# Audio tower on one core: given stores from two queues, turnings as transposes, token rows by two queues, palette hats in halves

## The chip, the cores and the metric

The program runs on one core of one Trainium2 chip. The metric is the device time of one execution in microseconds; the time before is the median of three runs. A row of the profile is an execution of the same program taken by the hardware profiler.

## What is computed

The input x is 64 sequences of 750 frames with 16 features, all float32. Nine stages follow one another, each but the first as `h = h + stage(layernorm(h))`:

```
h = tokens(x)             # patches of 16 frames, stride 8 -> T=92 rows, @ W.T + b, normalised: (64, 92, 64)
h = h + L0_attn(LN(h))    # fast weights: 8 heads of 32 a sequence position, a delta-rule recurrence
h = h + L0_ffn(LN(h)); h = h + L1_attn(LN(h)); h = h + L1_ffn(LN(h))
h = h + L2_attn(LN(h)); h = h + L2_ffn(LN(h))
h = h + L3_attn(LN(h))    # palette attention
h = h + L3_ffn(LN(h))
```

The palette attention, cut to what matters here (4 branches, 15 keys a token and branch, a 16 x 16 palette):

```
I, P = rope(x @ Wi), rope(x @ Wp)
topk_idx = top_k(causal(I P^T * scale), 15)         # per token and branch
P_n = l2n(P[topk_idx])                              # gathered unit keys
rel = concat(P_n P_n^T, I_n . P_n, delta)           # 15 + 2 numbers a key
hid = silu-like(rel @ W1 + b1); z = tanh(hid' @ Wc + bc); mix = hid' @ Wm + bm
w = softmax(mix)
V = sum_k w * bilinear(palette, z)                  # bilinear = product of two "hats" max(0, 1 - |place - site|)
y = mean over branches of V @ Wo
```

## The kernel before

Each stage is a function with a block of one program per engine; semaphores order the engines, and every engine works through its own program in the order in which the code is written. There is no scheduler: the order of rows on an engine is the order of the code. SyncE (SP) issues most transfers. The functions that the diff touches:

- **tokens** (from L115). The rows of x stand in 16 groups (NG) of G = 4 sequences. SP loads a group into one of two buffers; PE (L153 to L155) makes three matmuls a sequence, two over the rows and one for the bias, 12 a group; ACT copies the group's PSUM bank to h. PE, SP and ACT run a counted loop of eight turns with two groups in each. PE waits for the end of its own group before it gives SP the buffer back.
- **fw_given** (from L253), the inputs of the fast weights, one sequence s of 64 after the other. PE projects (L338), ACT computes exponentials (`features`) and copies the value fields into `made` (L372), DVE makes the key and query fields (L400 is its first write to `made`), and SP stores all five fields of the sequence, 92 x 5 x 256 floats, in one transfer (L307) and beta in another (L308). There are two `made` buffers; `made_out` counts 32 for a sequence, and ACT (L371) and DVE (L399) wait for it before they write a buffer again.
- **fw_solve** (from L421), 16 batches of 23 blocks each for two sides h = 0, 1. PE's program for a batch is: turn the keys (L621), gram products (L636, L651), turn `fs_gs` (L662) and beta (L668); after ACT and DVE have inverted, `back` turns `fs_tp` (L681), and products follow (L697 and others). The turnings L662 and L681 are plain matmuls against the identity. Side h = 0 and side h = 1, and the halves of each, lie in different rows and columns of the array: L662 has 32 rows in and 46 columns out at column 0 or 64; L681 has 46 rows in and 32 columns out at one of four positions. A plain float32 matmul leaves two MATMUL records in the trace, a transpose one.
- **palette_attention** (from L2607), 64 sequences, software-pipelined: while one sequence's relative features and hidden layer run, the hats of the one before are formed. DVE writes `hat = place - site` (L3120, two buffers of 2 x 736 columns) and counts `away`; ACT takes the absolute value (L2943) and `relu(1 - .)` (L2947); DVE multiplies one half by the shares that PE has turned into PSUM (`turn_shares` L2810, `weigh` L3139); the products follow. In `activations` ACT runs the absolute value behind superblock 0 of the hidden layer and the relu behind superblock 1 (L2920 is the hidden layer's activation). Later in the sequence's turn `keep` copies 12 PSUM tiles of gathered rows (`take_rows` L2910) for the next sequence; between the copies j = 8 and 9 it copies the next sequence's turned input (`take_xT` L2895), from which PE projects (`project` L2707).

## Time and profile before

| | us |
|---|---|
| median of three runs | 7759.69 (7758.46 to 7765.02) |
| profiled execution | 7767.54 |
| its span | 7765.8 |

| engine | busy us | share of the span | instructions |
|---|---|---|---|
| PE, matmul | 5823.1 | 75% | 88298 |
| PE, weight load | 3997.2 | 51% | 88298 |
| DVE | 4759.2 | 61% | 10371 |
| ACT | 2861.9 | 37% | 5138 |
| POOL | 58.2 | 1% | 100 |

Busy time is that of an engine's own records; matmuls overlap one another and are modelled at their ends. The stages do not overlap much: tokens fill the first 77 us, fw_given lies in 172 to 500 us, fw_solve in 525 to 1870, palette attention in 4357 to 7350. The granted TensorE clock, as a share of full speed, is in the stage rows below.

### The profile page before, as it was taken

What the parts mean: (1) busy time and instruction counts of PE and PEld (TensorE: products, weight loads), DVE (VectorE), ACT (ScalarE), POOL (GpSimd) and SP (SyncE); (2) the same over time, 40 slices, a digit from 0 to 9 for tenths busy, and PEclk for the clock granted to TensorE, in tenths of its full rate; (3) what the DMA queues carried; (4) which work ended last, traced back from release to release, by engine and by line L of the source; (5) the groups of instructions that cost most, each with busy time, mean ns of one, the idle gap of its engine ahead of it and who ended that gap; (6) DMA issues with size and microseconds to landing.
All of it is one profiled execution on the core that took longest, in us unless ns stands there. A gap on an engine that the chain in (4) does not pass through costs nothing. (4 is left out here: it accounts for less than half of the span.)

```text
span 7765.8 us, 203822 instructions
## 1 busy us (share of the span) xinstructions
PE 5823.1 (75%) x88298; PEld 3997.2 (51%) x88298; DVE 4759.2 (61%) x10371; ACT 2861.9 (37%) x5138; POOL 58.2 (1%) x100
## 2 busy tenths in 40 slices
PE   3657777776578886357668588888888888888798
PEld 3236655665568885244224244444445444444476
DVE  4873232231897886655888666666666666666643
ACT  1433322322000001214663355444545445455444
POOL 0000000000000000000000000000000000000000
PEclk9775555555789897668779799999999999999899
DMA  0221111111111000100000000000000000000000
GB/s 26 94 86 36 45 35 39 46 29 41 58 38 38 15 16 8 55 16 2 1 3 2 9 2 2 2 2 2 2 2 2 2 2 2 2 2 2 11 1 9
DMA packets 136245, 152.77 MB, mean 20 GB/s; under 512 B 31079, under 2 KB 116255, under 8 KB 135199
## 3 DMA queue, kind: packets, MB, share of 16 engines
q1 hardware_dynamic: 133968, 137.44, 6.3%
q8 instruction: 716, 11.73, 0.6%
q10 hardware_dynamic: 1359, 1.95, 0.1%
q14 instruction: 202, 1.65, 0.1%
HBM read 77.05 MB, written 62.50 MB: 18 GB/s over the span
## 5 line engine op out<-in xcount | busy, mean ns | idle before, releaser
L2742 PE MATMUL ps<-pal_onehot,pal_gram 128*92 128x465 f32 (+1 forms) x1536 | 783.8, 593 | 81.1 <-DVE pal_onehot L3154 80.7
L2910 ACT ACTIVATE pal_rext<-ps 92x465 f32<-92x465 f32 (+1 forms) x768 | 424.5, 553 | 705.6 <-PE ps L2742 705.6
L3154 DVE TENSOR_SCALAR pal_onehot<-ps,pal_key_sb 92x465 f32<-92x465 f32 (+1 forms) x768 | 520.6, 690 | 235.1 <-PE ps L2734 234.5
L2762 PE MATMUL ps<-pal_rel,pal_w_sb 128*128 128x450 f32 (+1 forms) x768 | 445.7, 665 | 186.9 <-DVE pal_rel L3102 186.9
L2752 PEld LDWEIGHTS ps<-pal_onehot,pal_rext 128*51 128x51 f32 x15872 | 442.4, 137 | 227.5 <-issue 101.6
L2752 PE MATMUL ps<-pal_onehot,pal_rext 128*51 128x45 f32 x15872 | 483.4, 227 | 59.6 <-ACT pal_rext L2910 37.3
L862 DVE TENSOR_TENSOR fs_share<-ps,fs_mask 128x384 f32<-128x384 f32 x64 | 30.1, 534 | 704.9 <-PE ps L651 704.9
L1074 PE MATMUL ps<-fr_terms,ident 123*123 123x192 f32 x2304 | 433.3, 352 | 0.0
L1078 PE MATMUL ps<-fr_terms,ident 123*123 123x192 f32 (+1 forms) x1560 | 336.3, 376 | 123.2 <-DVE fr_terms L1194 122.9
L1074 PEld LDWEIGHTS ps<-fr_terms,ident 123*123 123x123 f32 x2304 | 426.7, 206 | 0.0
L2920 ACT ACTIVATE pal_act<-ps,pal_b1s 128x450 f32<-128x450 f32 (+1 forms) x384 | 249.0, 648 | 481.1 <-PE ps L2762 479.1
L2742 PEld LDWEIGHTS ps<-pal_onehot,pal_gram 128*92 128x92 f32 x1536 | 217.1, 165 | 390.3 <-DVE pal_onehot L3154 370.6
L1078 PEld LDWEIGHTS ps<-fr_terms,ident 123*123 123x123 f32 x1560 | 316.1, 223 | 143.0 <-DVE fr_terms L1194 143.0
L1127 ACT ACTIVATE fr_he<-fr_hx 123x96 f32<-123x96 f32 x128 | 36.1, 282 | 926.5 <-DVE fr_hx L1161 926.5
L3102 DVE TENSOR_TENSOR pal_rel<-ps,pal_own_sb 128x450 f32<-128x450 f32 (+1 forms) x384 | 244.5, 637 | 202.0 <-PE ps L2752 202.0
L2734 PE MATMUL ps<-pal_spread,pal_rows 128*92 128x465 bf16 (+1 forms) x768 | 280.8, 379 | 60.8 <-DVE pal_spread L3148 60.8
L1960 PE MATMUL ps<-pair_diff,pair_mlp_sb 128*32 128x368 f32 x1472 | 210.0, 629 | 134.0 <-ACT pair_diff L2040 133.7
L2099 DVE TENSOR_TENSOR pair_diff<-pair_qk 128x1472 f32<-128x1472 f32 x192 | 302.8, 1618 | 2.9 <-ACT pair_qk L2028 2.6
L338 PE MATMUL ps<-fw_w,fw_oT 128*92 128x512 f32 (+1 forms) x384 | 205.7, 686 | 117.2 <-ACT fw_oT L354 65.9
L2040 ACT ACTIVATE pair_diff<-pair_diff 128x1472 f32<-128x1472 f32 x192 | 263.3, 1372 | 81.2 <-DVE pair_diff L2099 81.1
L3087 DVE TENSOR_SCALAR pal_across<-pal_hat,pal_site_sb 120x736 f32<-120x736 f32 x512 | 283.1, 596 | 0.0
L2762 PEld LDWEIGHTS ps<-pal_rel,pal_w_sb 128*128 128x128 f32 x768 | 125.7, 206 | 254.6 <-issue 242.8
(485 smaller groups left out, 11832.1 us busy)
## 6 DMA issues: line engine op xcount, KB each, us to landing
fw_fields<-fw_made SPq DMA_DIRECT2D x64, 460.0 KB
fs_xq<-fw_fields SPq DMA_DIRECT2D x32, 368.0 KB, 5.3
fr_z<-fw_z SPq DMA_DIRECT2D x32, 184.5 KB
fr_state<-fw_r SPq DMA_DIRECT2D x16, 369.0 KB
fs_xr<-fw_fields SPq DMA_DIRECT2D x32, 184.0 KB, 5.1
fs_xv<-fw_fields SPq DMA_DIRECT2D x32, 184.0 KB, 3.8
fs_xw<-fw_fields SPq DMA_DIRECT2D x32, 184.0 KB, 3.1
fw_r<-fs_r SPq DMA_DIRECT2D x64, 92.0 KB, 2.7
```

What stands on the lines that cost most here:

```text
L1074: nc.tensor.matmul(out, one, terms[:, g, TERMS - (DH - j) * GE:TERMS - (DH - j - 2) * GE], start=False, stop=False)
L1078: ins = nc.tensor.matmul(out[:, 0:w * GE], one, terms[:, g, s * GE:(s + w) * GE], start=False, stop=(s + 2 >= n))
L2040: nc.scalar.activation(own, own, ACT.Relu).then_inc(relu_ready, 1)
L2099: nc.vector.tensor_tensor(to, q, k, ALU.subtract).then_inc(diff_ready, 1)
L2734: nc.tensor.matmul(ps[0:T, SPREAD_AT[j % 2]:SPREAD_AT[j % 2] + (hi - lo) * KM], rows[:, (j // 3) * T:(j // 3 + 1) * T], spread[:, lo * KM: ...
L2742: nc.tensor.matmul(ps[0:T, GATHER_AT[j % 2]:GATHER_AT[j % 2] + (u1 - u0) * KM], gram[:, :], onehot[:, h, u0 * KM:u1 * KM], start=True, sto ...
L2752: ins = nc.tensor.matmul(ps[h * RH:h * RH + RM, at_:at_ + RN], rext[:, h, b * RS:(b + 1) * RS, :].rearrange("t s f -> t (s f)"), onehot[:, ...
L2762: nc.tensor.matmul(ps[:, HIDDEN_AT[s % 2]:HIDDEN_AT[s % 2] + wide], w1[:, :], rel[:, s % 2, 0:wide], start=True, stop=True).then_inc(hidde ...
L2910: nc.scalar.activation(rext[0:T, h, u0:u1, 0:KM], ps[0:T, GATHER_AT[j % 2]:GATHER_AT[j % 2] + (u1 - u0) * KM].rearrange("t (s k) -> t s k" ...
L2920: nc.scalar.activation(hid[:, lo:hi], ps[:, HIDDEN_AT[s % 2]:HIDDEN_AT[s % 2] + hi - lo], ACT.Silu, bias=b1s[:, 0:1], scale=SILU).then_inc ...
L3087: ins = nc.vector.tensor_scalar(across[:, :, s * PH:(s + 1) * PH], by_block, site[:, s:s + 1], None, ALU.mult)
L3154: nc.vector.tensor_scalar(onehot[0:T, h, u0 * KM:u1 * KM], ps[0:T, SPREAD_AT[j % 2]:SPREAD_AT[j % 2] + (u1 - u0) * KM], key[:, 0:1], None, ...
```

## The change

Four edits. (1) `tokens`: the loops are written out, there are four row buffers, even groups are loaded from SP's queue and odd ones from ACT's, and PE no longer waits for the end of its own group. (2) `fw_given`: SP stores the first three fields, and ACT, right after its own copy, the last two; a sequence now counts 48. (3) `fw_solve`: the turning of `fs_gs` for side h = 0, and that of `fs_tp` for h = 0, e = 0, are written as transposes, the others stay matmuls. (4) `palette_attention`: the hats are made in two halves of 736 columns each; the four steps leave `activations` and stand in `keep` behind the copies j = 4, 6, 7 and 9; `weigh` waits for both halves.

```diff
@@ -115,17 +115,19 @@
 def tokens(nc, m, c):
 
     with Layer(nc) as ctx:
-        rows = ctx.enter_context(nc.sbuf_tensor("tok_rows", [128, 2, G * ROWS], F32))
+        rows = ctx.enter_context(nc.sbuf_tensor("tok_rows", [128, 4, G * ROWS], F32))
...
+        rows_loaded = [ctx.enter_context(nc.semaphore(f"tok_rows{k}")) for k in range(4)]
         done = ctx.enter_context(nc.semaphore("tok_done"))
...
+
+        def load(queue, n):
+            if n >= 4:
+                queue.wait_ge(done, n - 3)
+            queue.dma_start(rows[:, n % 4, :], c["tok_rows"][:, n * G * ROWS:(n + 1) * G * ROWS]).then_inc(rows_loaded[n % 4], 16)
 
         @block.sync
         def _(sp):
@@ -133,38 +135,33 @@
...
-            with sp.Fori(0, NG // 2) as i:
-                for u in range(2):
-
-                    sp.wait_ge(rows_free, i * 2 + u + 1)
-                    sp.dma_start(rows[:, u, :], c["tok_rows"][:, bass.ds((i * 2 + u) * (G * ROWS), G * ROWS)]).then_inc(rows_loaded[u], 16)
+            for n in range(0, NG, 2):
+                load(sp, n)
 
         @block.tensor
         def _(pe):
-            pe.sem_inc(rows_free, 2)
             pe.wait_ge(weights, 64)
-            with pe.Fori(0, NG // 2) as i:
-                for u in range(2):
-                    pe.wait_ge(rows_loaded[u], i * 16 + 16)
-                    pe.wait_ge(psum_free, i * 2 + u + 1)
...
-
-                    pe.wait_ge(done, i * 2 + u + 1)
-                    pe.sem_inc(rows_free, 1)
+            for n in range(NG):
+                pe.wait_ge(rows_loaded[n % 4], 16 * (n // 4 + 1))
+                if n >= 2:
+                    pe.wait_ge(psum_free, n - 1)
+                for q in range(G):
+                    out = m.ps[0:T, n % 2 * 512 + q * D:n % 2 * 512 + (q + 1) * D]
+                    at = q * ROWS
+                    nc.tensor.matmul(out, rows[:, n % 4, at:at + T], w[:, 0:D], start=True, stop=False)
+                    nc.tensor.matmul(out, rows[:, n % 4, at + 1:at + 1 + T], w[:, D:2 * D], start=False, stop=False)
+                    last = nc.tensor.matmul(out, m.ones[:, 0:T], b[:, :], start=False, stop=True)
+                last.then_inc(done, 1)
 
         @block.scalar
         def _(act):
-            act.sem_inc(psum_free, 2)
-            with act.Fori(0, NG // 2) as i:
-                for u in range(2):
-                    act.wait_ge(done, i * 2 + u + 1)
-                    nc.scalar.activation(m.h[:, bass.ds((i * 2 + u) * (G * D), G * D)], m.ps[0:T, u * 512:u * 512 + G * D], ACT.Copy).then_inc(psum_free, 1)
+            load(act, 1)
+            load(act, 3)
+            for n in range(NG):
+                act.wait_ge(done, n + 1)
+                nc.scalar.activation(m.h[:, n * G * D:(n + 1) * G * D], m.ps[0:T, n % 2 * 512:n % 2 * 512 + G * D], ACT.Copy).then_inc(psum_free, 1)
+                if n % 2 and n + 4 < NG:
+                    load(act, n + 4)
 
 
...
@@ -298,16 +297,14 @@
...
                 sp.dma_start(f.r[k, :, FW_CE:], zeros[0:DH, :]).then_inc(padded, 16)
-            fields = f.fields[:, :, 0:FW_CE].rearrange("f s (t e) -> s t f e", t=T)
             beta = f.beta.rearrange("s (t e) -> s t e", t=T)
             for s in range(B):
                 u = s % 2
                 sp.wait_ge(dve_made, s + 1)
-                sp.wait_ge(act_read, s + 1)
-                sp.dma_start(fields[s], made[:, u, :].rearrange("t (f e) -> t f e", f=FW_FIELDS)).then_inc(made_out[u], 16)
+                sp.dma_start(fields[s][:, 0:VWF, :], made[:, u, 0:VWF * 256].rearrange("t (f e) -> t f e", f=VWF)).then_inc(made_out[u], 16)
                 sp.dma_start(beta[s], made_beta[:, u, :]).then_inc(made_out[u], 16)
-            sp.wait_ge(out0, 32 * (B // 2))
-            sp.wait_ge(out1, 32 * (B // 2))
+            sp.wait_ge(out0, 48 * (B // 2))
+            sp.wait_ge(out1, 48 * (B // 2))
...
@@ -368,8 +365,10 @@
                     act.wait_ge(dve_made, s - 1)
                 nc.scalar.activation(be[:, u, :], ps[0:T, at + BB:at + BB + 16], ACT.Exp, scale=-1.0).then_inc(be_ready, 1)
                 if s >= 2:
-                    act.wait_ge(made_out[u], 32 * (s // 2))
+                    act.wait_ge(made_out[u], 48 * (s // 2))
                 nc.scalar.activation(made[:, u, VWF * 256:], ps[0:T, at + VV:at + VV + 512], ACT.Copy).then_inc(act_read, 1)
+                act.wait_ge(act_read, s + 1)
+                nc.scalar.dma_start(fields[s][:, VWF:, :], made[:, u, VWF * 256:].rearrange("t (f e) -> t f e", f=2)).then_inc(made_out[u], 16)
 
...
                 if s >= 2:
-                    dve.wait_ge(made_out[u], 32 * (s // 2))
+                    dve.wait_ge(made_out[u], 48 * (s // 2))
                 step(nc.vector.tensor_tensor(per_head(made[:, u, 0:512]), per_head(qk[:, :]), inner(small[:, 2, :], DH), ALU.mult))
...
@@ -659,7 +658,11 @@
                             t = k * FW_SUB + j
                             for h in FW_SIDES:
                                 r = rows(h, k // 2)
-                                ins = nc.tensor.matmul(ps[h * 64:h * 64 + FW_WC, at[k] + j * 32:at[k] + (j + 1) * 32], gs[r, b % 3, :, t], m.ident[r, r], start=True, stop=True)
+                                to = ps[h * 64:h * 64 + FW_WC, at[k] + j * 32:at[k] + (j + 1) * 32]
+                                if h == 0:
+                                    ins = nc.tensor.transpose(to, gs[r, b % 3, :, t], m.ident[r, r])
+                                else:
+                                    ins = nc.tensor.matmul(to, gs[r, b % 3, :, t], m.ident[r, r], start=True, stop=True)
                 ins.then_inc(pre_full, 4)
                 pe.wait_ge(beta_sorted, b + 1)
                 o = bank(n + GRAM + 4)
@@ -678,7 +681,11 @@
                         for h in FW_SIDES:
                             r = slice(h * 64, h * 64 + FW_WC)
                             for e in range(2):
-                                ins = nc.tensor.matmul(ps[rows(h, e), at + j * FW_WC:at + (j + 1) * FW_WC], tp[r, 32 * e + 8 * k + j, :], m.ident[r, r], start=True, stop=True)
+                                to = ps[rows(h, e), at + j * FW_WC:at + (j + 1) * FW_WC]
+                                if h == 0 and e == 0:
+                                    ins = nc.tensor.transpose(to, tp[r, 32 * e + 8 * k + j, :], m.ident[r, r])
+                                else:
+                                    ins = nc.tensor.matmul(to, tp[r, 32 * e + 8 * k + j, :], m.ident[r, r], start=True, stop=True)
                     ins.then_inc(pre_full, 1)
 
             def times(k, stage, given, parts):
@@ -2918,10 +2925,6 @@
                     act.wait_ge(hidden_ready, n * NSUP + s + 1)
                     lo, hi = FIRST[s] * RN, FIRST[s + 1] * RN
                     nc.scalar.activation(hid[:, lo:hi], ps[:, HIDDEN_AT[s % 2]:HIDDEN_AT[s % 2] + hi - lo], ACT.Silu, bias=b1s[:, 0:1], scale=SILU).then_inc(act_ready, 1)
-                    if s == 0 and not first:
-                        hats_away(n - 1, 1 - p)
-                    if s == 1 and not first:
-                        hats(n - 1, 1 - p)
...
 
@@ -2938,23 +2941,30 @@
                 ins.then_inc(z_ready, 1)
                 nc.scalar.activation(mix[:, :].rearrange("p (b r) -> p b r", r=wide), out[:, 2], ACT.Identity, bias=hbias[:, 2:3]).then_inc(mix_ready, 1)
 
-            def hats_away(n, p):
+            def hats_away(n, p, k):
+                own = hat[:, p, k * HATS:(k + 1) * HATS]
                 act.wait_ge(away, n + 1)
-                nc.scalar.activation(hat[:, p, 0:2 * HATS], hat[:, p, 0:2 * HATS], ACT.Abs).then_inc(abs_ready, 1)
-
-            def hats(n, p):
-                act.wait_ge(abs_ready, n + 1)
-                nc.scalar.activation(hat[:, p, 0:2 * HATS], hat[:, p, 0:2 * HATS], ACT.Relu, bias=1.0, scale=-1.0).then_inc(hat_ready, 1)
+                nc.scalar.activation(own, own, ACT.Abs).then_inc(abs_ready, 1)
+
+            def hats(n, p, k):
+                own = hat[:, p, k * HATS:(k + 1) * HATS]
+                act.wait_ge(abs_ready, n * 2 + k + 1)
+                nc.scalar.activation(own, own, ACT.Relu, bias=1.0, scale=-1.0).then_inc(hat_ready, 1)
+
+            HAT_STEPS = {4: (hats_away, 0), 6: (hats, 0), 7: (hats_away, 1), 9: (hats, 1)}
 
...
 
-            def keep(n, more=True):
+            def keep(n, p=None, more=True):
                 if more:
                     stage_x(n + 1)
                 for j in range(NCUT):
                     take_rows(n, j)
+                    if p is not None and j in HAT_STEPS:
+                        hat_step, k = HAT_STEPS[j]
+                        hat_step(n - 1, p, k)
                     if j == 8 and more:
                         take_xT(n + 1)
 
@@ -2980,7 +2990,7 @@
                 if not first:
                     values(n - 1)
                 if not last:
-                    keep(n + 1, more)
+                    keep(n + 1, p, more)
 
...
@@ -2994,8 +3004,9 @@
             for n in range(ROUNDS * BODY + 1, B):
                 sequence(n, n % 2, last=(n == B - 1), more=(n < B - 2))
             mix_exps(B - 1)
-            hats_away(B - 1, (B - 1) % 2)
-            hats(B - 1, (B - 1) % 2)
+            for k in range(2):
+                hats_away(B - 1, (B - 1) % 2, k)
+                hats(B - 1, (B - 1) % 2, k)
             copy_shares(B - 1)
             values(B - 1)
 
@@ -3134,7 +3145,7 @@
 
             def weigh(n, p):
                 dve.wait_ge(shares_turned, n + 1)
-                dve.wait_ge(hat_ready, n + 1)
+                dve.wait_ge(hat_ready, n * 2 + 2)
                 by_block = hat[:, p, HATS:2 * HATS].rearrange("p (b y) -> p b y", y=PH)
                 nc.vector.tensor_tensor(by_block, by_block, inner(ps[0:CH, SHARES_AT:SHARES_AT + NBLK], PH), ALU.mult).then_inc(hats_ready, 1)
 
```

The order of instructions on an engine changes in these places. In fences of this kind a row is an instruction in program order, with its line, its kind, output and inputs, and the output's partitions and columns. The line numbers of the changed kernel differ: L636 is now L635, L651 is L650, L668 is L671, L2920 is L2927 and L2910 is L2917.

PE in fw_solve before, one batch from the gram products to the first products of the solution:

```order
L636 MATMUL ps<-fs_kt 64x64 x92
L651 MATMUL ps<-fs_kt 64x64 x46
L662 MATMUL ps<-ident,fs_gs 46x32 x128
L668 MATMUL ps<-ident,fs_xo 46x64 x2
L681 MATMUL ps<-ident,fs_tp 32x46 x128
L697 MATMUL ps<-fs_xv,fs_tt 32x32 x2
```

PE there in the changed kernel, with the number of each row (L663 and L686 are the transposes, L665 and L688 the plain matmuls; at the dots the pairs run on, to 64 pairs a batch, and another batch's rows follow):

```order
369 L635 MATMUL ps<-fs_kt 64x64 x92
370 L650 MATMUL ps<-fs_kt 64x64 x46
371 L663 MATMUL ps<-ident,fs_gs 46x32
372 L665 MATMUL ps<-ident,fs_gs 46x32
373 L663 MATMUL ps<-ident,fs_gs 46x32
...
642 L671 MATMUL ps<-ident,fs_xo 46x64 x2
643 L686 MATMUL ps<-ident,fs_tp 32x46
644 L688 MATMUL ps<-ident,fs_tp 32x46 x3
645 L686 MATMUL ps<-ident,fs_tp 32x46
```

Where one run of 128 alike instructions stood, transpose and matmul now alternate one by one, and at `fs_tp` one transpose alternates with three matmuls.

ACT in palette_attention before, at the head of a sequence's turn:

```order
L2920 ACTIVATE pal_act<-ps,pal_b1s 128x495
L2943 ACTIVATE pal_hat<-pal_hat 120x1472
L2918 REGISTER_ALU
L2920 ACTIVATE pal_act<-ps,pal_b1s 128x495
L2947 ACTIVATE pal_hat<-pal_hat 120x1472
L2918 REGISTER_ALU
L2920 ACTIVATE pal_act<-ps,pal_b1s 128x450
```

ACT there in the changed kernel, first that place, then the copies of gathered rows to which the hats have moved (L2947 is now the absolute value and L2952 the relu):

```order
L2927 ACTIVATE pal_act<-ps,pal_b1s 128x495
L2925 REGISTER_ALU
L2927 ACTIVATE pal_act<-ps,pal_b1s 128x495
L2925 REGISTER_ALU
L2927 ACTIVATE pal_act<-ps,pal_b1s 128x450
...
L2917 ACTIVATE pal_rext<-ps 92x31x15
L2947 ACTIVATE pal_hat<-pal_hat 120x736
L2916 REGISTER_ALU
L2917 ACTIVATE pal_rext<-ps 92x30x15
L2916 REGISTER_ALU
L2917 ACTIVATE pal_rext<-ps 92x31x15
L2951 ISA
L2952 ACTIVATE pal_hat<-pal_hat 120x736
L2916 REGISTER_ALU
L2947 ACTIVATE pal_hat<-pal_hat 120x736
```

The two long hat instructions have gone from between the hidden layer's activations, and four short ones stand among the twelve copies of the sequence's turn before.

## Rows read from the trace of the kernel before

**Rows 1.** Windows: stretch, length, busy us of each engine, granted clock, DMA share, GB/s

```profile
172.00:500.00 328.00, 208.11 (x416) 75.56 (x416) 267.80 (x686) 154.67 (x379) 0.00 (x0) 0.81 0.27 90
525.00:1870.00 1345.00, 990.93 (x38376) 827.76 (x38376) 384.37 (x832) 408.08 (x802) 48.61 (x80) 0.53 0.16 38
```

A queue's row has its packets, megabytes and share of the 16 DMA engines. The engines of a window stand in the order PE, weight load, DVE, ACT, POOL.

**Rows 2.** Timeline of tokens: start, length, engine, line, tile, idle before and its releaser

```profile
61.40 0.52 PE L154 MATMUL ps<-tok_w_sb,tok_rows 128*92 128x64 f32 x2
61.70 0.51 PE L155 MATMUL ps<-tok_b_sb,ones 128*92 128x64 f32 x2
63.25 1.28 ACT L167 ACT_TABLE_LOAD   x1 [4.30 <-PE ps L155]
72.18 1.28 ACT L167 ACT_TABLE_LOAD   x1 [4.30 <-PE ps L155]
```

**Rows 3.** Timeline of the given stage, SP's queue and DVE

```profile
333.61 0.25 SPq L307 DMA_DIRECT2D fw_fields<-fw_made  x1
338.65 0.25 SPq L307 DMA_DIRECT2D fw_fields<-fw_made  x1
336.43 0.69 DVE L400 TENSOR_TENSOR fw_made<-fw_qk,fw_small 92x512 f32<-92x512 f32 x1 [0.52 <-DMA fw_beta<-fw_made_beta]
```

**Rows 4.** Window 1890 to 1895 and ACT's queue in it; SP's queue 1900 to 1905

```profile
1890.00:1895.00 5.00, 0.00 (x0) 0.00 (x0) 0.00 (x0) 0.00 (x0) 0.00 (x0) 0.50 0.20 70
q10 hardware_dynamic: 228, 0.18, 10.3%
q1 hardware_dynamic: 460, 0.35, 20.5%
```

**Rows 5.** A page row (busy and mean ns, idle before), then PE's timeline in fw_solve

```profile
L862 DVE TENSOR_TENSOR fs_share<-ps,fs_mask 128x384 f32<-128x384 f32 x64 | 30.1, 534 | 704.9 <-PE ps L651 704.9
956.18 1.35 PE L662 MATMUL ps<-ident,fs_gs 32*46 32x32 f32 x55
958.51 2.81 PE L662 MATMUL ps<-ident,fs_gs 32*46 32x32 f32 x128 [0.98 <-issue]
962.53 1.73 PE L662 MATMUL ps<-ident,fs_gs 32*46 32x32 f32 x73 [1.21 <-issue]
882.78 3.44 PE L681 MATMUL ps<-ident,fs_tp 46*32 46x46 f32 x166
886.95 2.04 PE L681 MATMUL ps<-ident,fs_tp 46*32 46x46 f32 x90 [0.73 <-issue]
```

**Rows 6.** PE's timeline where transposes (L2715, L2404) stand ahead of plain matmuls

```profile
5874.90 0.95 PE L2715 MATMUL ps<-ident,pal_ip 92*64 92x92 f32 x10 [1.24 <-DVE pal_ip L3048]
5875.78 0.73 PE L2752 MATMUL ps<-pal_onehot,pal_rext 128*51 128x45 f32 x22
7455.68 0.48 PE L2404 MATMUL ps<-ident,xn 92*64 92x92 f32 x4
7456.00 1.45 PE L2435 MATMUL ps<-moe_w_sb,moe_g 128*92 128x64 f32 x16
```

**Rows 7.** Waits of the palette stage (us, times, longest), then its timeline at one sequence

```profile
DVE pal_hat L3139 <- ACT pal_hat L2947: 220.5, 64, 5.2
5866.82 0.25 PE L2810 MATMUL ps<-ident,pal_mixT 46*120 46x46 f32 x1
5867.50 1.42 ACT L2947 ACTIVATE pal_hat<-pal_hat 120x1472 f32<-120x1472 f32 x1
5869.02 0.92 DVE L3139 TENSOR_TENSOR pal_hat<-pal_hat,ps 120x736 f32<-120x736 f32 x1 [3.35 <-ACT pal_hat L2947]
5870.63 0.62 PE L2762 MATMUL ps<-pal_rel,pal_w_sb 128*128 128x450 f32 x1 [2.47 <-DVE pal_rel L3102]
```

**Rows 8.** Timeline of one sequence's hats on DVE and of the copies of gathered rows

```profile
5794.71 1.69 DVE L3120 TENSOR_TENSOR pal_hat<-pal_g,pal_grid_sb 120x1472 f32<-120x1472 f32 x1
5804.53 0.54 ACT L2910 ACTIVATE pal_rext<-ps 92x450 f32<-92x450 f32 x1 [0.48 <-PE ps L2742]
5805.48 0.77 PE L2707 MATMUL ps<-pal_w_sb,pal_xT 64*92 64x320 f32 x2
```

More of the change, by code:

```diff
@@ L121, in tokens @@
         weights = ctx.enter_context(nc.semaphore("tok_weights"))
-        rows0 = ctx.enter_context(nc.semaphore("tok_rows0"))
-        rows1 = ctx.enter_context(nc.semaphore("tok_rows1"))
-        rows_free = ctx.enter_context(nc.semaphore("tok_rows_free"))
+        rows_loaded = [ctx.enter_context(nc.semaphore(f"tok_rows{k}")) for k in range(4)]
         done = ctx.enter_context(nc.semaphore("tok_done"))
@@ L127, in tokens @@
         block = ctx.block()
-        rows_loaded = [rows0, rows1]
+        def load(queue, n):
+            if n >= 4:
+                queue.wait_ge(done, n - 3)
+            queue.dma_start(rows[:, n % 4, :], c["tok_rows"][:, n * G * ROWS:(n + 1) * G * ROWS]).then_inc(rows_loaded[n % 4], 16)
         @block.sync
@@ L145, in _ @@
             pe.wait_ge(weights, 64)
-            with pe.Fori(0, NG // 2) as i:
-                for u in range(2):
-                    pe.wait_ge(rows_loaded[u], i * 16 + 16)
-                    pe.wait_ge(psum_free, i * 2 + u + 1)
-                    for q in range(G):
-                        out = m.ps[0:T, u * 512 + q * D:u * 512 + (q + 1) * D]
-                        at = q * ROWS
-                        nc.tensor.matmul(out, rows[:, u, at:at + T], w[:, 0:D], start=True, stop=False)
-                        nc.tensor.matmul(out, rows[:, u, at + 1:at + 1 + T], w[:, D:2 * D], start=False, stop=False)
-                        last = nc.tensor.matmul(out, m.ones[:, 0:T], b[:, :], start=False, stop=True)
-                    last.then_inc(done, 1)
-                    pe.wait_ge(done, i * 2 + u + 1)
-                    pe.sem_inc(rows_free, 1)
+            for n in range(NG):
[9 more added lines that the diff above has]
+                last.then_inc(done, 1)
@@ L291, in per_head @@
             return ap.rearrange("p (h j) -> p h j", j=DH)
+        fields = f.fields[:, :, 0:FW_CE].rearrange("f s (t e) -> s t f e", t=T)
         @block.sync
```

## The prediction, made before the changed kernel was run

> **What bounds the kernel now.** I read the busy shares first, then the profile's windows over each of the four touched stages, then in each stage the timeline and what ends its waits. The average tells little: PE is busy 75% of the span, but the four edits lie in stages with four different limits, so each is priced in its own.
>
> In tokens the engines pass a group round a ring. The ACT table loads of two successive turns of the loop, each for two groups, start at 63.25 and 72.18, so a pair takes 8.93 us and the eight pairs 71.4 us [rows 2]. The reader is to see there that ACT waits 4.30 us for PE's last product of a group: PE sets the pace, and its own halts between groups (for the buffer, for ACT's table load) come on top.
>
> In the given stage one sequence takes 338.65 − 333.61 = 5.04 us between two issues of the fields' store. DVE's first write to `made` (L400) waits 0.52 us for the landing of a transfer, not for an engine [rows 3]. Over the stage ACT is busy 155 of 328 us, DVE 268, and the DMA share is 0.27 [rows 1]: about four of the 16 DMA engines' worth, 90 GB/s. The stage waits for its stores.
>
> In fw_solve DVE waits 704.9 us in total (44 us a batch) for PE's gram products at L862 [rows 5], while PE is busy 991 of 1345 us [rows 1]. PE's program, in the order it is written, is the path; what is added to it or taken from it in the turnings counts in full. The granted clock is 0.53 there, close to the 1.2 GHz level.
>
> In the palette stage DVE waits 220.5 us over 64 sequences in `weigh` (L3139) for ACT's relu (L2947) [rows 7]. In the sequence shown, the shares are turned at 5867.07, but the relu runs from 5867.50 to 5868.92; DVE has been idle 3.35 us when `weigh` begins at 5869.02, and the next hidden-layer matmul has waited 2.47 us behind the `rel` operation that stands after it on DVE. That wait is on the path.
>
> **The change, part by part.** The sums are made against the profiled execution, 7767.5 us; it is 7.8 us above the median of the runs, which is taken off at the end.
>
> *Tokens.* PE's twelve matmuls of a group follow each other at 61.70 − 61.40 = 0.30 us [rows 2], so 16 groups at PE's pace take 16 × 12 × 0.307 = 58.9 us (0.307 is the mean over the three of a sequence). Loads are ahead with four buffers, and one table load remains of eight. 71.4 − 58.9 = 12.5 us are to be had; the first group may come up to 1 us later, as three more loads stand with the weights. I take −12, with bounds −9 and −12.5.
>
> *Given.* The bytes, and the packets of 1 KB, stay the same; they are spread over two queues. What two queues give is shown where both load at once: from 1890 to 1895 ACT's queue moves 228 packets, with 70 GB/s in all; in 1900 to 1905 SP's queue alone moves 460 packets at a share of 20.5%, against 0.20 for both together [rows 4]. A second queue halved each, and the total stayed. So the store takes as long as before: 0. ACT's extra issue (0.25 us, as SP's in [rows 3]) lies in its idle half. ACT's store can start before DVE's part is ready, but the store engines are already busy with the previous sequence. I take +3 for the third transfer's completion and the stage's end. If the stores did get faster, DVE would bound: 0.52 us a sequence less at most, 64 × 0.52 = −33. Bounds −33 and +6. The Trainium skill, "DMA: Bandwidth & Descriptors", section on issuing engines, says that transfers issued from several engines run on the same 16 DMA engines and that only issue time is saved; by that rule, too, this term is 0, and the two windows agree.
>
> *Turnings.* Now the 256 records of the `fs_gs` turning take 8.1 us a batch (956.18 to 964.26), with 2.81 us for 128 of them in the steady run: 0.022 us a record, as the two sides run beside each other in the array. The 256 of the `fs_tp` turning take 6.2 us here, and I take 6.6 as their mean [rows 5]. The edit turns 64 and 32 of these 256 instructions into transposes of one record; 96 records a batch go. But it alternates transpose and matmul, one by one. What a change of kind costs is here [rows 6]: ten transposes at 5874.90 and the first narrow matmul behind them at 5875.78, 0.88 us for what at the transposes' pace, (7456.00 − 7455.68) / 4 = 0.08 us, is 0.79: +0.09 us. Ahead of a matmul over the full array (L2435) the same transpose costs nothing extra. I read this as: a transpose uses the whole array's width, so that a narrow matmul behind it finds the array divided in another way and must wait until it is empty; and the other way round. Two things are lost then: the sides no longer overlap, and each alternation costs two changes.
> One `fs_gs` pair: transpose 0.08 + matmul of two records 0.16 + two changes of 0.10 (0.09 in the row, a little more at half clock) = 0.44 us, ×64 = 28.2, less 8.1: +20.1. One `fs_tp` group: transpose 0.08, three matmuls that still overlap, 6 × 0.025 = 0.15, and two changes 0.20 = 0.43, ×32 = 13.8, less 6.6: +7.2. Together +27.3 a batch, ×16 = +437 us. Lower bound: records at 0.05, changes at 0.09, 0.34 and 0.38 us: +19 a batch, +305. Upper: changes at twice the row's, 0.18: 0.60 and 0.59 us, +42.6, +680. I take +437, next to the row.
> The Trainium skill, "TensorEngine Tiling (Array Packing)", key properties of the tiling modes, says that changing the mode, not merely the tile, drains TensorE, and its restrictions say that column tiling rules out transpose mode for float32; by these the edit is a mode change per instruction, and the matmul behind ten transposes [rows 6] agrees for one change.
>
> *Hats.* They leave the place between the hidden layer's activations. `weigh` is then released by the turned shares: from 5867.07 + 0.06 instead of 5869.02, 1.89 us earlier. The work moved, four halves of some 0.75 us (half of 1.42 and a little for the start), stands in the turn before. Its input is written by 5796.40 [rows 8], and the copy j = 4 comes after 5800, so ACT does not wait for it. A copy there takes 0.54 us and has 0.48 us of idle before it [rows 8]: a half makes the next copy about 0.3 late, the one behind catches up. What is late at the end of `keep` is partly covered, as PE has the projection L2707 (0.77 us) between. I take 0.13 late a sequence, bounds 0 and 0.9. 1.89 − 0.13 = 1.76, × 63 = −111, bounds −119 and −60. The last sequence's hats, in four steps now, cost 0.4: −110.
>
> Sum: 7767.5 − 12 + 3 + 437 − 110 = 8085.5; less 7.8: 8078 us.
>
> **The rivals.**
> 1. *The transposes run beside the matmuls like the matmuls did.* For it: the h = 1 half is untouched, and nothing in the trace shows a transpose between 32-row tiles. Then 96 records a batch go: 64 × 0.022 + 32 × 0.025 = 2.2 us, ×16 = −35, or 0 where the h = 1 side sets the pace. Time: 7767.5 − 12 + 3 − 35 − 110 − 7.8 = 7606, or 7641. It ends faster; it holds when a change of kind costs less than (12 − 3 + 110) / (16 × 192 changes) = 0.04 us. Against it: the 0.09 us [rows 6]. The Trainium skill, "Perfetto Trace Analysis", section on transposes, says that logical transposes should be transposes and not standard matmuls; by that rule the change gains here.
> 2. *The sides serialise, but changes are free.* Pairs 0.24 or less, since only the transpose is alone: ×64 = 15.4, less 8.1, +7.3; groups 0.23 × 32 = 7.4, +0.8; +130 in 16 batches. Time 7767.5 − 12 + 3 + 130 − 110 − 7.8 = 7771, near no change.
> 3. *The hats delay `keep`.* If each half shifts the gathers by its whole 0.3 excess and two of them count before the end, and `weigh` gains little because DVE finds something else late, the stage gains 0 to +70 instead of −110: 8190 to 8260 with the forecast's turnings. The idle of 0.48 before each copy speaks against it.
> 4. *The given stage falls to DVE's pace:* −33 beside any of the others. The two windows [rows 4] speak against it.
>
> **How the numbers follow.** The forecast (turnings at full price) has 0.58, and its own range is 7935 to 8250; rival 1 has 0.27, rival 2 0.08 (which splits on both sides of no change), rival 3 0.04 and rival 4 0.03. The two signs hold much of the chance, so the range goes from rival 1's time with a little of rival 4's, 7590, up to 8250. Within 0.2% (about what a measurement of this kernel can tell from no change) lies only part of rival 2: 0.03; faster, rival 1 and some of 2: 0.31; slower, 0.66.
>
> **What would show it.** In the profile after, fw_solve's window should be some 440 us longer with about 1,536 records fewer, the transposes alone between two matmuls of 0.2 us distance, and DVE's wait at L862 grown by as much. `weigh` should begin 0.1 us after the shares are turned, with its wait for the relu gone and the palette stage some 110 us shorter. The given stage should keep about 5.04 us a sequence. Tokens should end 12 us earlier with one table load. The forecast is wrong if a transpose beside a narrow matmul costs nothing, which would show at once as pairs of less than 0.15 us.

## The result and the profile after

The changed kernel takes 8131.89 us (median of three, 8131.4 to 8141.47) against 7759.69: ratio 1.0482, 95% interval 1.0458 to 1.0506. The forecast was 8078, slower. The profiled execution is 8141.47 us, its span 8139.7, so +373.9 us of span over the one before. From the first to the last record of each stage's own tiles in the two traces:

| stage | before, us | after, us | difference | forecast |
|---|---|---|---|---|
| tokens, up to the last record of the layer norm behind them | 108.76 | 98.22 | -10.5 | -12 |
| fw_given (with its layer norms) | 398.62 | 402.62 | +4.0 | +3 |
| fw_solve | 1361.98 | 1858.57 | +496.6 | +437 |
| palette attention | 3059.21 | 2936.33 | -122.9 | -110 |
| everything else | | | +6.7 | 0 |

Windows of the changed kernel that answer to those of fw_solve and of the palette stage (stretch, length, busy us of PE, weight load, DVE, ACT, POOL, granted clock, DMA share, GB/s):

```profile
518.00:2359.50 1841.50, 1553.95 (x36840) 1169.71 (x36840) 384.61 (x832) 408.25 (x802) 48.53 (x80) 0.53 0.11 28
4854.00:7724.00 2870.00, 2498.92 (x36582) 1429.56 (x36582) 1968.72 (x5392) 1468.94 (x2616) 0.00 (x0) 0.96 0.01 2
```

In fw_solve the records fell from 38,376 [rows 1] to 36,840, by the 1,536 that were counted, DVE, ACT and POOL did the same work, the granted clock stayed 0.53, and the stretch is 496.5 us longer. Fewer instructions took more time. PE's timeline there (start, length, line, tile) shows why:

```profile
535.29 0.26 PE L663 MATMUL ps<-ident,fs_gs 32*46 32x32 f32 x1
535.48 0.36 PE L665 MATMUL ps<-ident,fs_gs 32*46 32x32 f32 x2
535.77 0.26 PE L663 MATMUL ps<-ident,fs_gs 32*46 32x32 f32 x1
...
612.54 0.26 PE L686 MATMUL ps<-ident,fs_tp 46*32 46x46 f32 x1
612.73 0.37 PE L688 MATMUL ps<-ident,fs_tp 46*32 46x46 f32 x6
613.03 0.26 PE L686 MATMUL ps<-ident,fs_tp 46*32 46x46 f32 x1
```

The matmul starts 0.19 us behind the transpose ahead of it, and the next transpose 0.29 us behind the first record of that matmul; so one pair takes 0.48 us (535.77 − 535.29), and one group of `fs_tp` 0.49 us. Before, 128 records stood in one row of 2.81 us [rows 5]. Over a batch the `fs_gs` turning takes 30.9 us where it took 7.9 (means over 16), that of `fs_tp` 15.6 where it took 6.8: 16 × (23.0 + 8.9) = +510 us, of which the stage shows 497.

The waits of the changed kernel's fw_solve (us in all, times, longest):

```profile
DVE fs_share L869 <- PE ps L650: 822.1, 15, 62.1
ACT fs_gc L794 <- PE ps L665: 517.7, 16, 34.0
DVE fs_tc L874 <- ACT fs_bc L798: 476.1, 16, 31.5
```

DVE's wait for the gram products was 704.9 us [rows 5] and grew by 117 only. The rest shows one step later: ACT waits for the turned `fs_gs` (137.3 us before in the same view), and DVE for what ACT copies from it (110.3 before).

The palette stage, at a sequence like the one shown before [rows 7]:

```profile
6210.42 0.25 PE L2817 MATMUL ps<-ident,pal_mixT 46*120 46x46 f32 x1
6210.81 0.92 DVE L3150 TENSOR_TENSOR pal_hat<-pal_hat,ps 120x736 f32<-120x736 f32 x1 [1.53 <-PE ps L2817]
6212.41 0.62 PE L2769 MATMUL ps<-pal_rel,pal_w_sb 128*128 128x450 f32 x1 [0.66 <-DVE pal_rel L3113]
```

`weigh` now begins 0.14 us behind the end of the turn of the shares (1.95 before), is released by PE, and PE's hidden-layer matmul waits 0.66 us instead of 2.47. ACT's timeline among the copies:

```profile
5791.78 0.56 ACT L2917 ACTIVATE pal_rext<-ps 92x465 f32<-92x465 f32 x1 [0.51 <-PE ps L2749]
5793.19 0.56 ACT L2917 ACTIVATE pal_rext<-ps 92x465 f32<-92x465 f32 x1 [0.85 <-PE ps L2749]
5793.65 0.80 ACT L2947 ACTIVATE pal_hat<-pal_hat 120x736 f32<-120x736 f32 x1
5794.36 0.53 ACT L2917 ACTIVATE pal_rext<-ps 92x450 f32<-92x450 f32 x1
5795.20 0.56 ACT L2917 ACTIVATE pal_rext<-ps 92x465 f32<-92x465 f32 x1 [0.31 <-PE ps L2749]
```

The copy behind a half has lost its wait, the next one waits for PE again: the half fits into ACT's idle time. From the first to the last of the twelve copies it takes 13.61 us on average, 13.75 before.

Tokens: ACT's copies of the last groups, with no table load between them, 3.68 us apart (12 × 0.307):

```profile
62.20 0.38 ACT L162 ACTIVATE h<-ps 92x256 f32<-92x256 f32 x1 [3.30 <-PE ps L153]
65.88 0.38 ACT L162 ACTIVATE h<-ps 92x256 f32<-92x256 f32 x1 [3.30 <-PE ps L153]
```

### The profile page after: what moved, and what is told of

Same layout as the page of the kernel before. It is cut to its first block and busy times, and to the rows that moved or that the text cites. A ratio compares the mean times of both kernels' runs of the same rounds, so it can differ in the third digit from the quotient of the medians.

```text
span 8139.7 us, 200831 instructions
## 1 busy us (share of the span) xinstructions
PE 6361.5 (78%) x86762; PEld 4306.3 (53%) x86762; DVE 4759.7 (58%) x10371; ACT 2848.4 (35%) x5259; POOL 58.3 (1%) x100
## 3 DMA queue, kind: packets, MB, share of 16 engines
q14 instruction: 203, 1.66, 0.1%
## 5 line engine op out<-in xcount | busy, mean ns | idle before, releaser
L2749 PE MATMUL ps<-pal_onehot,pal_gram 128*92 128x465 f32 (+1 forms) x1536 | 833.5, 627 | 54.1 <-DVE pal_onehot L3165 54.1
L2917 ACT ACTIVATE pal_rext<-ps 92x465 f32<-92x465 f32 (+1 forms) x768 | 422.6, 550 | 579.5 <-PE ps L2749 573.3
L2759 PEld LDWEIGHTS ps<-pal_onehot,pal_rext 128*51 128x51 f32 x15872 | 410.2, 129 | 203.7 <-issue 105.7
L2759 PE MATMUL ps<-pal_onehot,pal_rext 128*51 128x45 f32 x15872 | 449.1, 218 | 52.0 <-ACT pal_rext L2917 37.4
L2769 PE MATMUL ps<-pal_rel,pal_w_sb 128*128 128x450 f32 (+1 forms) x768 | 400.4, 603 | 72.6 <-DVE pal_rel L3113 72.6
L2927 ACT ACTIVATE pal_act<-ps,pal_b1s 128x450 f32<-128x450 f32 (+1 forms) x384 | 249.0, 648 | 500.8 <-PE ps L2769 500.1
L665 PE MATMUL ps<-ident,fs_gs 32*46 32x32 f32 x2048 | 372.4, 272 | 1.1 <-issue 1.1
```

The source lines that it names most:

```text
L665: ins = nc.tensor.matmul(to, gs[r, b % 3, :, t], m.ident[r, r], start=True, stop=True)
L2749: nc.tensor.matmul(ps[0:T, GATHER_AT[j % 2]:GATHER_AT[j % 2] + (u1 - u0) * KM], gram[:, :], onehot[:, h, u0 * KM:u1 * KM], start=True, sto ...
L2759: ins = nc.tensor.matmul(ps[h * RH:h * RH + RM, at_:at_ + RN], rext[:, h, b * RS:(b + 1) * RS, :].rearrange("t s f -> t (s f)"), onehot[:, ...
L2769: nc.tensor.matmul(ps[:, HIDDEN_AT[s % 2]:HIDDEN_AT[s % 2] + wide], w1[:, :], rel[:, s % 2, 0:wide], start=True, stop=True).then_inc(hidde ...
L2917: nc.scalar.activation(rext[0:T, h, u0:u1, 0:KM], ps[0:T, GATHER_AT[j % 2]:GATHER_AT[j % 2] + (u1 - u0) * KM].rearrange("t (s k) -> t s k" ...
```

## The experiments

The theory after the result: what costs is each change of the array's division between two neighbouring instructions of PE, since it ends the overlap of tiles; a transpose divides the columns otherwise than a narrow matmul. The rival: transposes of small tiles, or transposes beside products of any shape, are slow. And for the other stages: the given stage is bound by the bytes its stores move, and the palette gain is a matter of place. The experiments ran on two other occasions: in those of e1 to e4 the kernel before took 7742 us, in those of e5 to e8 7748.

**e1, plain turnings.** Both turnings again as before the change, the rest changed:

```diff
-                                to = ps[h * 64:h * 64 + FW_WC, at[k] + j * 32:at[k] + (j + 1) * 32]
-                                if h == 0:
-                                    ins = nc.tensor.transpose(to, gs[r, b % 3, :, t], m.ident[r, r])
-                                else:
-                                    ins = nc.tensor.matmul(to, gs[r, b % 3, :, t], m.ident[r, r], start=True, stop=True)
+                                ins = nc.tensor.matmul(ps[h * 64:h * 64 + FW_WC, at[k] + j * 32:at[k] + (j + 1) * 32], gs[r, b % 3, :, t], m.ident[r, r], start=True, stop=True)
```

(and the same at `fs_tp`).

> The changed kernel with both turnings of fw_solve as plain matmuls again; tokens, given and hats stay changed. Theory (the loss is the alternation of kinds in the turnings): fw_solve falls from 1858.6 us back to 1362 us, the whole to 8132 - 497 = 7635 us, 1.6% faster than the kernel before. Rival (part of the +497 us comes from the given stage's layout of stores or from something that follows it, such as the clock): fw_solve stays above 1400 us and the whole above 7675.

7616.75 us, ratio 0.9841 (0.9827 to 0.9854). fw_solve is 1347.4 us long, 15 shorter than expected and than in the trace of before. With plain turnings it takes 1340 to 1362 us in the eight traces that have them, the trace of before being the longest. The other three edits are worth −125 us together (7616.75 against 7741.97), the turnings about +500.

**e2, runs of transposes.** The same transposes and matmuls as in the change; only the loops are turned inside out:

```diff
-                for pair in ((0, 2), (1, 3)):
-                    for j in range(FW_SUB):
-                        for k in pair:
-                            for h in FW_SIDES:
+                for h in FW_SIDES:
+                    for pair in ((0, 2), (1, 3)):
+                        for j in range(FW_SUB):
+                            for k in pair:
```

(and at `fs_tp`, in each quarter of a batch, the 8 transposes first and then the 24 matmuls)

> The changed kernel with the same transposes and matmuls in another order: all 64 transposes of a batch's fs_gs first, then the 64 matmuls; of fs_tp 8 transposes, then 24 matmuls, four times. Changes of kind a batch fall from 192 to about 10. Theory (a change costs about 0.1 us and the sides do not overlap across it): transposes 64 x 0.08 + matmuls 128 records x 0.025 to 0.05 = 8 to 12 us for fs_gs (30.9 now), 8 to 12 for fs_tp (15.6 now), the whole 7650 to 7710. Rival (a transpose of a 32-row tile, or a matmul of one side alone, is slow in itself, at the 0.19 us it takes now): fs_gs stays at 20 us or more, the whole above 7900.

7631.2 us, ratio 0.9862 (0.9847 to 0.9877), below the expected 7650 to 7710. Of its timeline:

```profile
1039.79 0.58 PE L663 MATMUL ps<-ident,fs_gs 32*46 32x32 f32 x14
1040.29 5.38 PE L665 MATMUL ps<-ident,fs_gs 32*46 32x32 f32 x128
...
1046.70 0.79 PE L686 MATMUL ps<-ident,fs_tp 46*32 46x46 f32 x8
1047.42 1.44 PE L688 MATMUL ps<-ident,fs_tp 46*32 46x46 f32 x48
```

With the same instructions the 500 us are gone. The 64 transposes of `fs_gs` take 2.3 us a batch, some 0.03 each, so a small transpose is not slow. Those of `fs_tp`, with 46 rows, all in one place of the array, stand 0.07 us apart (the mean over the run). But nothing is won over plain matmuls: `fs_gs` takes 7.7 us a batch (7.7 in e1), as the h = 1 matmuls alone take 5.4, and `fs_tp` 8.4 (6.4 in e1), with two changes in each quarter.

**e3 and e5, kinds in a row.** Blocks of PE instructions on the identity, put into the kernel before; one run of the block is:

```diff
+            for i in range(64):
+                tr(at(i, 0), lhs(0, i), id_[r(0, i), r(0, i)])
+                ins = mm(at(i, 1), lhs(1, i), id_[r(1, i), r(1, i)], start=True, stop=True)
+            fence(ins, 4)
```

> The kernel before with a block of TensorE instructions between the given stage and fw_solve, eleven runs of 64 to 128 instructions on the identity, each waited for: transposes of 32-row tiles alone; such matmuls of one side alone; of both sides alternating (as before the change); transpose and matmul alternating (as changed); the same in fours; full-array matmuls alone; transpose alternating with full-array matmul; full-array matmul alternating with the 32-row matmul; 64-row matmul alternating with it; 32-row matmul onto all 128 columns alternating with it; full transposes alone. Theory (a transpose uses the full width, and what costs is the change of the array's division): transposes alone 0.08 us or less each, alternating with the narrow matmul 0.48 a pair, with the full-array matmul no more than the two alone, full-array matmul with narrow matmul as dear as transpose with narrow matmul, with no transpose in it. Rival (what costs is transpose against product, whatever the division): transpose with full-array matmul is dear, full-array matmul with narrow matmul is cheap.

> The kernel before with a second block of such runs, now behind tokens where the granted clock was 1.0; each run has 64 turns of its pattern. Runs seen before: 32-row transposes, narrow matmuls of one side, of both sides, transpose with narrow matmul, full-array matmuls. New: 32-row transpose with a 32-row matmul onto all 128 columns; that matmul alone; 128-row transpose with full-array matmul; that transpose alone; that transpose with a narrow matmul; 32-row full-width matmul with full-array matmul. Theory (what is paid for is a change of how the array is divided, in rows or columns, and a transpose always takes the full width): 32-row transpose with 32-row full-width matmul, and 128-row transpose with full-array matmul, cost no more than their parts alone; the other mixed pairs pay 0.1 us or more a change; the prices fall less than by half at twice the clock, to about 0.09. Rival (a transpose next to any product pays): those two pairs are dear too.

In what follows a narrow matmul or transpose is one as in `fs_gs`: 32 rows and 46 columns, in a column tile of its own. Windows of e3, in order narrow transposes alone, narrow matmuls of one side, both sides alternating, transpose with narrow matmul, transpose with full-array matmul, full-array with narrow matmul, 64-row with narrow matmul, 32-row matmul onto 128 columns with narrow matmul:

```profile
515.60:517.50 1.90, 1.90 (x64) 1.75 (x64) 0.00 (x0) 0.00 (x0) 0.00 (x0) 0.50 0.00 0
517.50:522.90 5.40, 5.33 (x129) 5.19 (x128) 0.00 (x0) 0.00 (x0) 0.00 (x0) 0.50 0.01 3
522.90:528.60 5.70, 5.63 (x256) 5.42 (x256) 0.00 (x0) 0.00 (x0) 0.00 (x0) 0.50 0.02 6
528.60:558.50 29.90, 29.85 (x192) 21.63 (x192) 0.00 (x0) 0.00 (x0) 0.00 (x0) 0.50 0.00 1
597.30:644.80 47.50, 47.43 (x192) 39.17 (x192) 0.00 (x0) 0.00 (x0) 0.00 (x0) 0.50 0.00 1
644.80:699.50 54.70, 54.67 (x256) 46.57 (x256) 0.00 (x0) 0.00 (x0) 0.00 (x0) 0.50 0.00 1
699.50:740.60 41.10, 41.04 (x257) 32.76 (x256) 0.00 (x0) 0.00 (x0) 0.00 (x0) 0.50 0.00 1
740.60:795.30 54.70, 54.65 (x256) 46.46 (x256) 0.00 (x0) 0.00 (x0) 0.00 (x0) 0.50 0.00 1
```

Windows of e5: transpose with narrow matmul, full-array matmuls alone, 32-row transpose with 32-row matmul onto all columns, that matmul alone, 128-row transpose with full-array matmul, that transpose alone:

```profile
90.50:120.20 29.70, 29.68 (x192) 21.51 (x192) 0.00 (x0) 0.00 (x0) 0.00 (x0) 1.00 0.00 1
120.40:148.00 27.60, 27.54 (x129) 27.38 (x128) 0.00 (x0) 0.00 (x0) 0.00 (x0) 1.00 0.00 1
148.00:163.60 15.60, 15.54 (x193) 15.43 (x192) 0.00 (x0) 0.00 (x0) 0.00 (x0) 1.00 0.01 2
163.70:177.60 13.90, 13.86 (x128) 13.73 (x128) 0.00 (x0) 0.00 (x0) 0.00 (x0) 1.00 0.00 1
177.60:208.50 30.90, 30.85 (x192) 30.78 (x192) 0.00 (x0) 0.00 (x0) 0.00 (x0) 1.00 0.00 1
208.60:216.70 8.10, 8.02 (x64) 7.01 (x64) 0.00 (x0) 0.00 (x0) 0.00 (x0) 1.00 0.01 2
```

From first to last start, by 64 turns of a pattern, in us a turn. The last column is what a turn takes beyond its parts alone, divided by the two changes in it:

| pattern | a turn | its parts alone | a change costs |
|---|---|---|---|
| 32-row transpose | 0.026 | | |
| narrow matmul, one side | 0.079 | | |
| narrow matmuls, both sides | 0.084 | 0.158 | 0 |
| 32-row transpose, narrow matmul | 0.464 | 0.105 | 0.18 |
| four of each in turn (half a change a pair) | 0.169 | 0.105 | 0.13 |
| 32-row transpose, full-array matmul | 0.735 | 0.450 | 0.14 |
| full-array matmul, narrow matmul | 0.850 | 0.503 | 0.17 |
| 64-row matmul, narrow matmul | 0.637 | 64-row not run alone | |
| 32-row matmul onto 128 columns, narrow matmul | 0.850 | 0.289 | 0.28 |
| 128-row transpose, narrow matmul | 0.593 | 0.200 | 0.20 |
| 32-row matmul onto 128 columns, full-array matmul | 1.121 | 0.634 | 0.24 |
| 32-row transpose, 32-row matmul onto 128 columns | 0.237 | 0.236 | 0 |
| 128-row transpose, full-array matmul | 0.477 | 0.545 | 0 |

The last two rows decide against the rival: a transpose beside a product costs nothing where both use all columns and the same rows. Three patterns pay with no transpose in them at all, and the closest to the kernel's pair is the 32-row matmul onto 128 columns beside the narrow matmul: the rows are 32 in both, the division of the columns alone changes, and a change costs 0.28 us. So the change of division is what is paid for, 0.13 to 0.28 us, and an fp32 transpose here behaves like an instruction of full width. What happens inside the array is not shown; the starts show that the overlap ends. With both sides in turn neighbouring starts are mostly 0.006 to 0.007 us apart. In the mixed run the two kinds stand 0.17 and 0.19 us apart, and the two records of one narrow matmul 0.10 (0.007 when alone).

Two expectations of these blocks failed. That of e3 had a transpose beside a full-array matmul cost no more than the two alone; the 32-row transpose pays 0.14 us a change there. Only e5 drew the change of rows into the theory, and only with equal rows is the pair free. In e5, at a granted clock of 1.00 instead of 0.50, the mixed run was to be cheaper and is not. It has 0.464 us a turn in both.

**e4, given as before.** e1, and the given stage's store in one piece from SP's queue:

```diff
-                act.wait_ge(act_read, s + 1)
-                nc.scalar.dma_start(fields[s][:, VWF:, :], ...)
-                sp.dma_start(fields[s][:, 0:VWF, :], made[:, u, 0:VWF * 256]...)
+                sp.wait_ge(act_read, s + 1)
+                sp.dma_start(fields[s], made[:, u, :]...)
```

> Plain turnings and the given stage's stores as before; only tokens and hats changed. Theory (a second queue gives nothing in the given stage and costs its third completion): 4 us less than with the divided stores, 7631 us. Rival (the divided stores gain, hidden by something later): up to 30 us more.

7610.53 us, ratio 0.9836 (0.9823 to 0.985): with e1's 0.9841 the whole cannot tell the two apart. In the stage itself e4 has 398.3 us and e1 400.9, from store to store 5.113 and 5.156 us. Over all traces the stage takes 397.1 to 398.6 us with one queue (before, e3, e4, e5) and 398.5 to 404.3 with two (the changed kernel, e1, e2, e6, e7): the second queue gives nothing and costs some 3 us on average.

**e8, four buffers.** e4 with four `made` buffers instead of two:

```diff
-        made = ctx.enter_context(nc.sbuf_tensor("fw_made", [T, 2, FW_FIELDS * 256], F32))
+        made = ctx.enter_context(nc.sbuf_tensor("fw_made", [T, 4, FW_FIELDS * 256], F32))
-                if s >= 2:
-                    dve.wait_ge(made_out[u], 32 * (s // 2))
+                if s >= 4:
+                    dve.wait_ge(made_out[s % 4], 32 * (s // 4))
```

> As e4 (plain turnings, given stores on SP's queue as before), with four buffers for the given fields instead of two, so that ACT and DVE wait for the store of the sequence four back. Theory (the stage is bound by how many bytes a microsecond its stores move): the stage stays at 398 us within 3. Rival (it waits for the latency of the last store, which one more buffer covers): it falls to DVE's pace, up to 33 us less, 7578.

7615.06 us, ratio 0.983 (0.9814 to 0.9847), not to be told from e4's 0.9836. Three windows of 300 us in the stage, of e8, of e4 and of the changed kernel:

```profile
178.00:478.00 300.00, 190.46 (x393) 70.59 (x391) 259.52 (x668) 145.07 (x361) 0.00 (x0) 0.84 0.28 94
```

```profile
178.00:478.00 300.00, 191.89 (x381) 68.16 (x379) 251.62 (x648) 141.66 (x350) 0.00 (x0) 0.83 0.28 94
```

```profile
178.00:478.00 300.00, 189.12 (x375) 69.09 (x373) 247.67 (x637) 145.66 (x347) 0.00 (x0) 0.80 0.27 93
```

93 to 94 GB/s and a DMA share of 0.27 to 0.28 in all three, whatever the number of queues and buffers; in its steady part e8 issues a store every 5.12 us, as e4 does. By the engines' own records the stage is 10 us shorter, 388.2 against 398.3, neither the expected 0 nor 33. But nothing of that is gained. The last record of the stage comes earlier, since the engines run further ahead of the stores, and the first record of fw_solve comes at the same time. In e8, then in e4:

```profile
486.62 0.25 DVE L407 RECIPROCAL fw_made_beta<-fw_small 92x16 f32<-92x16 f32 x1
505.81 1.76 DVE L881 MEMSET fs_tp<- 128x2048 f32 x1 [18.94 <-PEq L255]
```

```profile
496.86 0.25 DVE L405 RECIPROCAL fw_made_beta<-fw_small 92x16 f32<-92x16 f32 x1
505.85 1.76 DVE L879 MEMSET fs_tp<- 128x2048 f32 x1 [8.74 <-PEq L255]
```

The stores set when the next stage begins, with two buffers or four.

**e6, whole hats among the copies.** e1 with two steps of 1472 columns instead of four of 736:

```diff
-            HAT_STEPS = {4: (hats_away, 0), 6: (hats, 0), 7: (hats_away, 1), 9: (hats, 1)}
+            HAT_STEPS = {4: (hats_away, 0), 7: (hats, 0)}
```

> Plain turnings (as e1), and the hats moved as in the change but not halved: the absolute value of all 1472 columns behind copy 4, the relu behind copy 7, 1.42 us each. Theory (the gain is the place; what lies among the copies is covered as long as a piece is not much longer than the idle time of a copy): 1.42 against 0.4 us of idle before a copy delays the next copy by 1.0, PE's next gather but one waits, and 0.2 to 1 us a sequence is given back: 7630 to 7680 on the chip where e1 takes 7617. Rival (even whole pieces are hidden): as e1 within 5 us.

7640.66 us, ratio 0.986 (0.9843 to 0.9876). The palette stage takes 2953.7 us, 17.3 more than in e1, 0.27 a sequence (2936.0 to 2936.4 in the five traces with halves in `keep`): the long pieces are not all covered, but `weigh` no longer waits for ACT.

**e7, halves in the old place.** e1 with the four short steps back in `activations`:

```diff
+                    if s == 0 and not first:
+                        for k in range(2):
+                            hats_away(n - 1, 1 - p, k)
+                    if s == 1 and not first:
+                        for k in range(2):
+                            hats(n - 1, 1 - p, k)
```

> Plain turnings (as e1), the hats halved as in the change but in the place before it: both absolute values behind superblock 0, both relus behind superblock 1. Theory (place is all): the wait of weigh for the relu is back and a little longer, as two halves take 1.6 us instead of 1.42, so the palette stage returns to 3059 us or up to 20 above: 7740 to 7760. Rival (halving by itself gains, since a half is ready earlier): under 7700.

7733.83 us, ratio 0.9982 (0.9972 to 0.9992), 6 us below the expected 7740 to 7760. The palette stage is back at 3045.8 us, where 3059 or more was expected; the old code there takes 3048.7 to 3061.7 us (e3, before and e5). The wait that the move had removed is back in e7:

```profile
DVE pal_hat L3148 <- ACT pal_hat L2950: 216.1, 63, 4.7
```

It was 220.5 [rows 7]. Of the gain of the hats, 109 us by these traces (3045.8 − 2936.4), the place gives 92 (3045.8 − 2953.7, e6) and halving within `keep` the other 17. With old-place traces up to 16 us longer the 92 may as well be 108; the 17 rests on stages that repeat within 0.4 us. Halving in the old place gives no gain that these runs show.

## Why the prediction was right, and where it was off

The side and the size came out: 8131.89 against 8078, inside the forecast's own range of 7935 to 8250. That the total is only 54 us off is in part luck, as errors of opposite sign met in it, within the turnings and between the stages. By steps:

- **Turnings, +437 against +497.** The mechanism, a change of the array's division at every instruction, is shown by e2 (same instructions, other order, the loss gone) and by the mixed runs of e3 and e5. Of the term, both parts were mis-sized, in opposite directions. At `fs_gs` a transpose was put at 0.08 us and a narrow matmul at 0.16; alone they take 0.026 and 0.079. The 0.08 was the pace of transposes with 92 rows [rows 6]; those of 46 rows at `fs_tp` come near it (0.07 in e2), those of two 32-row tiles in turn do not. A change was put at 0.10 us, from one change behind ten transposes, and costs 0.18 in the blocks; why the row shows only 0.09 stays open. 0.24 + 0.20 = 0.44 stood against 0.10 + 0.36 = 0.46 in the blocks and 0.48 in the kernel. Sixteen batches of 64 pairs and 32 groups turned these 0.04 us, and 0.06 at `fs_tp`, into 73 us. The stage shows 60 against the trace of before, and 511 − 437 = 74 against e1's. "A little more at half clock" was wrong as a reason: the two clocks gave the same price. The Trainium skill, "TensorEngine Tiling (Array Packing)", key properties, says that a change of mode drains TensorE; the mixed runs without a transpose agree, at 0.17 to 0.28 us a change.
- **Where the loss shows.** The prediction said that DVE's wait at L862 would grow by the whole. It grew by 117 us; ACT's wait for the turned `fs_gs` and DVE's for ACT's copy took the rest. The likely reason, read from the order of the program and not tested by a run: the gram products of a batch stand ahead of the turning, so it is the engines that use the turned data that wait.
- **Hats, −110 against −123.** `weigh` moved by 1.82 us instead of 1.89, but the copies were not 0.13 us late, their twelve took 0.14 less. The period of a sequence, from one `weigh` to the next, fell from 46.55 to 44.62 us, by 1.93. The cover by the idle time of the copies held for halves of 0.80 us and was incomplete for wholes (e6). Part of the 123 is the trace of before: against e3's stage the gain is 112.
- **Given, +3 against +4.** The windows with two queues and one [rows 4] had told it; e4 and e8 agree that the bytes a microsecond are the bound. The +3 itself had no row behind it, and as the stage differs by up to 6 us between traces with two queues, its closeness is luck. The 5.04 us a sequence, read from one pair of stores, is 5.115 over all 64 in the same trace.
- **Tokens, −12 against −10.5.** The group's pace of 3.68 us came as worked out; PE's first matmul came 1.1 us later (6.73 against 5.60), a little beyond the bound of 1.
- **Rival 1**, transposes that run beside the others, is refuted by the 0.46 of the mixed run. Even in runs transposes gain nothing here (e2 against e1), since the other half of the tiles stays a matmul and sets the pace: both sides in turn take 0.084 us, one side alone 0.079. The Trainium skill, "Perfetto Trace Analysis", section on transposes, says that turnings should be transposes; this case does not agree, at +497 us alternating and no gain in runs. **Rival 2**, sides that no longer overlap but changes that cost nothing, is refuted by 0.464 against parts of 0.105. **Rivals 3 and 4** did not come: e6 shows the nearest to rival 3, at 17 us.

fw_solve grew by 497 us where its turnings grew by 510, which is within what the stage differs between traces: against e1 it grew by 511. Left open are the +6.7 us of the other stages, of which the depth, top-1 and pair stages show 1.6 to 3.2 us each; the same stages differ so between executions with equal code.

The best versions run have tokens and hats as changed and the turnings as before: e4, with the given stage as before too, took 7610.53 us, 1.6% less than the kernel before; e1 and e8, within 7 us of it, are not to be told from it.

## What to carry to other kernels

Where small matmuls of different tiles run side by side, keep the array's division the same from one instruction to the next: sort them by kind and tile shape, and count changes before counting records. Move an activation off the path into idle gaps, in pieces about as long as the gaps: here the place gave most of the gain (92 of 109 us), the smaller pieces 17. Before a transfer is divided over queues, compare a window with one queue to one with two.

## What the runs showed of the hardware that was not expected

- The same blocks of small float32 instructions took the same time at a granted clock of 0.50 (e3, 1.2 GHz) and 1.00 (e5, 2.4 GHz): 29.67 us for 64 mixed pairs, 27.11 us for 64 full-array matmuls onto 32 columns, 1.66 us for 64 narrow transposes. For these three the granted clock did not show in the time; narrow matmuls of both sides in turn took 5.38 us at 0.50 and 5.51 at 1.00.
- A 128-row transpose between two full-array matmuls costs less than alone: 0.477 us for a pair, with 0.424 for the matmul and 0.121 for the transpose by themselves.
- Narrow transposes of two row tiles follow each other every 0.026 us, a third of a narrow float32 matmul with its two records.
